# Two projections of the next batch woven matmul by matmul on TensorE

### Which function is being tuned?

```
x: (16, 512, 256) f32;  weights (256, 256)
xn = (x - mean) / sqrt(var + 1e-5)                  # per row
k, q, v = xn @ Wk.T + bk, xn @ Wq.T + bq, xn @ Wv.T + bv
attn = softmax(causal(q @ k.T / 16)) @ v            # per batch
xr, xk = mu * xn + (1 - mu) * (xn shifted by one row)
ffn = sigmoid(xr @ Wr.T) * (relu(xk @ Wk_ffn.T)**2 @ Wv_ffn.T)
out = x + attn + ffn
```

### What was edited?

t and v of batch b + 1 are issued as two stages. Stage h holds one half of t (12 matmuls become two times 6, of 512 columns) and two of the four tiles of v (12 matmuls of 256 columns), one of t and two of v in turn. Each stage waits at its head for the relu and for the tanh that free its two banks. ScalarE and VectorE take the halves out in the order t, v, t, v, where they took t, t, v, v. Batch 0 keeps its own way.

```diff
-            def project_t(b):
-                pe.wait_ge(x_lo_ready, 2 * b + 2)
-                if b > 0:
-
-                    pe.wait_ge(relu_ready, 2 * b)
-                for d in range(NC):
-                    three_passes(psum[:, T_BANK[d], :], [
-                        (halves(w_hi["m"], w_lo["m"], c, slice(d * P, (d + 1) * P)), halves(x_hi, x_lo, c, slice(0, S)))
-                        for c in range(NC)]).then_inc(t_ready, 1)
-
             def project_v(b):
                 for i in range(NT):
-                    if i % 2 == 0 and b > 0:
-
-                        pe.wait_ge(tanh_ready, 2 * b - 1 + i // 2)
                     last = three_passes(tile_of(V_BANK, i), [
...
+            def project_t_and_v(b):
+
+                pe.wait_ge(x_lo_ready, 2 * b + 2)
+                for h in range(2):
+
+                    pe.wait_ge(relu_ready, 2 * b - 1 + h)
+                    pe.wait_ge(tanh_ready, 2 * b - 1 + h)
+                    for_t = [pair for c in range(NC)
+                             for pair in passes(halves(w_hi["m"], w_lo["m"], c, slice(h * P, (h + 1) * P)), halves(x_hi, x_lo, c, slice(0, S)))]
+                    for_v = [[pair for c in range(NC)
+                              for pair in passes(halves(x_hi, x_lo, c, slice(i * P, (i + 1) * P)), halves(w_hi["v"], w_lo["v"], c, slice(0, D)))]
+                             for i in (2 * h, 2 * h + 1)]
+                    most = len(for_t) - 1
+                    for n, (s_t, m_t) in enumerate(for_t):
+                        of_t = nc.tensor.matmul(psum[:, T_BANK[h], :], s_t, m_t, start=(n == 0), stop=(n == most))
+                        if n == most:
+                            of_t.then_inc(t_ready, 1)
+                        for k in (2 * n, 2 * n + 1):
+                            i, at = divmod(k, len(for_t))
+                            of_v = nc.tensor.matmul(tile_of(V_BANK, 2 * h + i), for_v[i][at][0], for_v[i][at][1],
+                                                    start=(at == 0), stop=(at == most))
+                    of_v.then_inc(v_ready, 1)
...
                 if following:
-                    project_t(b + 1)
-                    project_v(b + 1)
+                    project_t_and_v(b + 1)
                 channel_mix(b)
...
-                    upper_t(b + 1)
-                    upper_v(b + 1)
+                    for h in range(2):
+                        upper_t(b + 1, (h,))
+                        upper_v(b + 1, (h,))
...
-                    lower_t(b + 1)
-                    lower_v(b + 1)
+                    for h in range(2):
+                        lower_t(b + 1, (h,))
+                        lower_v(b + 1, (h,))
                     transpose_prob_squares(b)
```

More of the change, by code:

```diff
@@ L329, in project_v, with passes @@
                         last.then_inc(v_ready, 1)
+            def passes(stationary, moving):
+                (s_hi, s_lo), (m_hi, m_lo) = stationary, moving
+                return (s_hi, m_hi), (s_hi, m_lo), (s_lo, m_hi)
+            def project_t_and_v(b):
[18 more added lines that the diff above has]
+                    of_v.then_inc(v_ready, 1)
             def transpose_w(n):
```

### What did one profiled run look like?

One profiled execution on the slowest core, in us unless ns is written; L12 is line 12 of the kernel. 1 busy time (PEld: TensorE's weight loads), 2 busy tenths in 40 slices (PEclk: granted clock), 3 DMA queues, 4 the chain that ended last, 5 costly groups with the idle time before them and its releaser, 6 DMA issues.

```text
span 356.6 us, 7104 instructions
## 1 busy us (share of the span) xinstructions
PE 351.5 (99%) x2441; PEld 328.7 (92%) x2441; DVE 318.6 (89%) x674; ACT 271.6 (76%) x609; POOL 211.8 (59%) x176
## 2 busy tenths in 40 slices
PE   8999999999999999999999999999999999999996
PEld 6888899999899999989999999999999999999996
DVE  3899999899999989999998999999899999687855
ACT  4889779596977959687795968779597887958650
POOL 5364838295682839558283855828486482747551
DMA  8505655684764768484575847647573644746003
GB/s 263 187 23 133 165 153 141 191 195 131 163 202 113 182 173 191 120 182 146 161 177 176 182 130 156 179 153 175 183 161 91 152 136 136 173 130 135 0 2 118
DMA packets 130291, 53.15 MB, mean 149 GB/s; under 512 B 108618, under 2 KB 126544, under 8 KB 130256
## 3 DMA queue, kind: packets, MB, share of 16 engines
q1 hardware_dynamic: 129552, 52.18, 55.8%
q10 hardware_dynamic: 544, 0.52, 0.4%
q0 software_dynamic: 160, 0.01, 0.0%
HBM read 27.14 MB, written 25.56 MB: 148 GB/s over the span
## 4 chain that ended last, share of the span: by engine, by line
PE 93%; DVE 3%; POOL 1%; ACT 1%; issue 1%; DVEq 0%
PE psum L291 29%; PE psum L293 29%; PE psum L292 29%; PE psum L341 2%; PE psum L411 2%; POOL act_lo L942 1%; PE psum L373 1%; DVE neg_max L792 1%; PE psum L359 1%; PE psum L334 0%; DVE mixr L707 0%; DVE stats L664 0%; DVE x_lo L684 0%; POOL act L938 0%; PE psum L436 0%
## 5 line engine op out<-in xcount | busy, mean ns | idle before, releaser
L927 POOL TENSOR_TENSOR x_all<-x_all,gate 128x512 f32<-128x512 f32 x30 | 38.8, 1316 | 90.6 <-DVE x_all L812 90.6
L611 ACT ACTIVATE probs<-psum,neg_max 128x512 f32<-128x512 f32 (+1 forms) x64 | 33.5, 527 | 36.4 <-DVE neg_max L792 36.3
L904 POOL TENSOR_TENSOR mixk_lo<-mixk,mixk_hi 128x1024 fp32r<-128x1024 f32 x15 | 36.2, 2410 | 20.7 <-ACT mixk_hi L554 20.7
L291 PE MATMUL psum<-v_hi,pT_hi 128*128 128x256 f32 x160 | 45.6, 285 | 0.0
L292 PE MATMUL psum<-v_lo,pT_hi 128*128 128x256 f32 x160 | 44.3, 277 | 0.0
L293 PE MATMUL psum<-v_hi,pT_lo 128*128 128x256 f32 x160 | 44.3, 277 | 0.0
L942 POOL TENSOR_TENSOR act_lo<-act,act_hi 128x512 fp32r<-128x512 f32 x31 | 39.5, 1300 | 0.0
L904 POOL TENSOR_TENSOR mixr_lo<-mixr,mixr_hi 128x1024 fp32r<-128x1024 f32 x16 | 38.4, 2400 | 1.3 <-ACT mixr_hi L554 1.3
L291 PE MATMUL psum<-w_hi_vf,act_hi 128*128 128x256 f32 x128 | 36.1, 282 | 0.5 <-POOL act_lo L942 0.5
L938 POOL TENSOR_TENSOR act<-relu 128x512 f32<-128x512 f32 x32 | 32.8, 1047 | 5.8 <-ACT relu L618 5.8
L291 PE MATMUL psum<-w_hi_r,mixr_hi 128*128 128x256 f32 x128 | 36.1, 282 | 0.0
(11 more groups left out here) (129 smaller groups left out, 1270.0 us busy)
## 6 DMA issues: line engine op xcount, KB each, us to landing
prob_rows<-probs SPq DMA_DIRECT2D x15, 640.0 KB, 2.9
raw_w<-prob_rows SPq DMA_DIRECT2D x60, 160.0 KB, 4.2
x_all<-in_L_attn_x SPq DMA_DIRECT2D x15, 512.0 KB, 4.7
out<-x_all SPq DMA_DIRECT2D x15, 512.0 KB, 4.2
xn_rows<-xn SPq DMA_DIRECT2D x14, 512.0 KB, 2.6
raw_qk<-xn_rows SPq DMA_DIRECT2D x56, 128.0 KB, 3.3
x_all<-in_L_attn_x SPq DMA_DIRECT2D x2, 256.0 KB, 3.8
out<-x_all SPq DMA_DIRECT2D x4, 128.0 KB, 1.7
```

The lines of the kernel that those rows point to most:

```text
L291: nc.tensor.matmul(dst, s_hi, m_hi, start=(n == 0), stop=False)
L611: nc.scalar.activation(probs[:, PROB_AT[i]:PROB_AT[i] + (i + 1) * P], score_tile(i, (i + 1) * P), ACT.Exp, bias=neg_max[:, i:i + 1], accum ...
L904: nc.gpsimd.tensor_tensor(lo[:, :, :], whole[:, :, :], f32(hi[:, :, :]), ALU.subtract).then_inc(lo_ready, 1)
L927: nc.gpsimd.tensor_tensor(x_all[:, b % SLOTS, two, :], x_all[:, b % SLOTS, two, :], gate[b % 2][:, two, :], ALU.add).then_inc(y_ready, 1)
```

### What were the times without the change?

| what | value |
|---|---|
| time, median of 3 runs | 357.98 us (357.88 to 358.19) |
| time of the profiled execution | 358.38 us |
| span of the profiled execution | 356.6 us |
| PE busy | 351.5 us (99%), 2441 matmuls |
| DVE busy | 318.6 us (89%) |
| ACT busy | 271.6 us (76%) |
| POOL busy | 211.8 us (59%) |
| granted TensorE clock, mean | 1.000 |
| PE in the chain that ended last | 93% of the span |

### What was expected?

It took a loop through VectorE, ScalarE and TensorE as the bound, 15.1 + 5.55 + 1.7 = 22.35 us per batch against 20.92. 15 times 1.3 us, 19.5 us, turned 357.98 into 377.5 us, range 372 to 382.

### Faster or slower?

Slower: a run takes 7.7% more time than it did.

The changed kernel takes 386.0 us (median of 6 runs, 384.41 to 386.26) against 358.21 us for the kernel before beside it. The ratio is 1.077, with a 95% interval of 1.0762 to 1.0783. The change costs 28 us. In one of the six runs the mean granted clock was 1.000, and it is the one that took 384.41 us; the five others had 0.996 and took 385.82 to 386.26 us.

A forecast was written before the change was run, and what follows sets the result against it.

The forecast's parts named there:

- TensorE must stand still at the head of the stage: First woven stage of t and v: TensorE idles about 1.2 us for the first tanh, in each of 15 batches.
- the second stage waits for nothing: Second woven stage: starts 2.8 us after the first, when both tanh are already done (by 159.4), so no idle time.
- the wait is not given back: Tanh on ScalarE: cannot come earlier, ending a 15.1 us chain from VectorE's transposition of the probabilities; 1.2 to 1.4 us lost per batch.
- The rival: ScalarE's idle 1.64 us before x_hi lets it run ahead, tanh is ready when asked, time stays 358.0 us; same 2%.
- the last term of the sum: Whole kernel: 15 batches at 1.3 us more each, 19.5 us added to 357.98 us.
- The loop: One batch around VectorE, ScalarE and TensorE: 15.1 + 5.55 + 1.7 = 22.35 us, against 20.92 before.
- 1.2 to 1.4: Extra us per woven batch, given after comparing 22.35 with 20.92 us; 1.3 was used for the total.
- The projections: Woven t and v matmuls on TensorE: take as long as t and v did before, 5.55 us.
- The tail: After the woven stages: ScalarE's t_first, t_hi and v_hi and VectorE's last v_lo, about 1.7 us.
- VectorE's and ScalarE's part: From transposing the probabilities through maxima, x's transposition and x_hi to tanh: 15.1 us, counted to the first tanh's end.
- a fall of the clock: TensorE after a pause: the clock may be granted lower, making the kernel slower still; no size given.
- the pace of the matmuls: Woven matmuls on TensorE: 36 per batch might change by 5 ns each way, 2.7 us in all.

### Why was the prediction wrong?

The main cause of the slowdown is one moved wait. v's first bank is the gates' first bank, and tanh must empty it. Before, the 12 matmuls of t (2.72 us) ran in between. The woven stage wants v's first matmul as its second, so it waits for tanh at its head. That wait alone, put into the kernel before without any weaving, took it from 358.04 to 382.67 us; the weaving with the gates in other banks, and so without the wait, took 358.93 against 358.06 us for the kernel before with the gates in the same other banks.

Right were these steps. That TensorE must stand still at the head of the stage in each of 15 batches: it did, 15 times. That the second stage waits for nothing: it started at 151.66 without an idle time. That the wait is not given back, since tanh ends a chain which starts behind the previous projections: the period is the sum of that loop, and with tanh moved 1.04 us ahead on ScalarE the period fell by 1.02 us. The rival, that ScalarE's idle time in front of x_hi (its rounding of the next batch's x) lets tanh come early, did not happen. This idle time is still 1.65 us (1.64 before), because ScalarE waits there for VectorE, which is in the same loop.

Wrong was the size. The prediction was 377.5 us, the time 386.0. The step that failed is the last term of the sum, 15 batches at 1.3 us more each ("15 times 1.3 is 19.5 us"). The runs showed 28 us, and the term was too small in two ways:

- The steady period. The loop had been summed as 22.35 us, 1.43 more than 20.92, and the sum then took 1.3, the middle of "1.2 to 1.4", where 1.2 is TensorE's wait. The trace has 22.67, 1.74 more than the measured 20.93. Where a loop has been summed, its sum is the period, and the idle time of one engine is no second estimate to be averaged with it. The loop's own terms were off too. From the start of tanh to TensorE's start was put at 0.62 us and was 0.81: one tanh alone has a median of 0.656 us before and 0.678 after, and TensorE started 0.13 us after that, for which the prediction had nothing. The projections were put at 5.55 and took 5.74. The tail, from the end of the projections to VectorE's next transposition of the probabilities, was put at 1.7 and took 1.97, since VectorE's second t_lo (0.6 us) now stands between the end of t_hi and the last v_lo. Against this, VectorE's and ScalarE's part, from that transposition to the start of tanh, shrank from 14.48 to 14.14; 0.13 of this lies between the starts of x_hi and relu (1.11 and now 0.98 us). With the wait alone it did not shrink (14.57). Small waits for TensorE are a likely reason, as VectorE's chain starts 1.97 us behind the projections in the woven order and 1.44 with the wait alone, but no run isolates them.
- The first batch. It was counted like the others and cost 3.8 us. There ScalarE reaches its first tanh 2.58 us after the start of the last gate matmul (30.48 to 33.06), where it is 0.83 us in a steady batch (147.12 to 147.95). TensorE was idle for 3.14 us, and the granted clock then fell to the lower level, which cost the work of 1.7 us at full clock. In the trace of the kernel before, this tanh was as late (30.59 to 33.17) while t had started at 31.15, so the longer wait could be read there. The prediction named a fall of the clock but put no number on it.

By the traces, the 14 later batches hold about 6 of the missing 8.5 us and the first one 2.5. That the weaving itself costs at most a little (2.7 us in all had been allowed for the pace of the matmuls) was right: where TensorE did not wait it was 0.87 us. The woven order also gained nothing.

The page "PSUM — Partial Sum Buffer" of the Trainium skill, section "PSUM bank collisions raise a hardware error", says that engines have to be kept apart by bank and quadrant of 32 partitions, or more simply by bank, and not by address. No run here shows what happens otherwise. In this kernel the wait has a plainer reason as well: one tanh reads two tiles of gates, a whole bank, and v's tiles overwrite those same columns. With the gates in other banks TensorE did not wait for tanh at all.

### What carries over to other kernels?

When matmuls are reordered, list for each PSUM bank who must empty it before its first write, and compare that moment with the new place of the write; work that stood in between was hiding a wait. If the releaser comes at the end of a chain that itself starts from this stage's results, sum the whole loop once around: where it is longer than the work of the busiest engine, that sum, not the idle time of one engine, is the new period. Check the first pass by itself, as its engines stand to one another differently; and before giving up the order, look for a bank that can be made free at that time. Here this took an earlier weighing of two attention tiles on VectorE and brought 386.0 back to 358.9 us.

### What did the runs show of the hardware that was not expected?

One idle time of 3.14 us on TensorE (and one of 3.15 us in the kernel with the wait alone) was followed by a granted clock of 0.66 over the 5 us from 34 to 39 us. The 14 later ones of 1.36 us left the clock at 1.00. In the kernel with tanh ahead of the two squarings a pause of 2.01 us (matmuls starting at 30.28 and 32.57) was followed by a fall too: the granted clock was 0.50 from 34 to 36 us.

The fall did not come in every run. One of six runs of the changed kernel had a mean clock of 1.000 and took 384.41 us, where the others had 0.996 and a median of 386.1. With the wait alone, one of four took 381.24 us at 1.000 and the others 382.64 to 382.87 at 0.996. So one fall cost 1.5 to 1.7 us here. No trace of a run without it was kept, so its pause is not known.

In the changed kernel the drop did not begin with the first matmul after the pause: the group of three (one matmul of 512 columns, two of 256) that starts at 34.44 still took 0.47 us, and the half pace showed from about 35 us on. The page "TensorE: Matmul & The Clock Gate" of the Trainium skill, section "Part 1: The HAM clock gate", describes a monitor that halves the array's clock to 1.2 GHz after idleness and gives it back after activity; both can be seen here, the fall at about 35.1 us and the return at about 38.5 us.

A TensorE that resumes after a wait is slower at first. The first 512-column matmul of the stage was followed after 0.31 us (148.76 to 149.07) where later ones are after 0.23. The later groups of three were 0.47 us apart too, against 0.467 where there was no wait; why that small rest stays was not looked into.
